# Gated linear attention and LoRA FFN in split fp32: scores, masks and projections placed after other products, norm weight folded into the output weights

## The edit

- Scores: of a head's two, the first stays behind P5, the second goes from behind P6 to behind P2. The first attend goes from behind P7 to behind P2, the second stays behind P4.
- Projections of position V0 go from behind P1, P5, P6, P2 to behind P6, P2, P7, P3.
- The norm weight multiplies the output weights (when they are split, on ScalarE and VectorE, one head at a time) and no longer the gated values. The high part of a gated value is now a copy on ScalarE (`gate_hi`); its low part stays on VectorE (`gate_lo`).
- In the lists of VectorE and ScalarE masks, gated values, joins and weight splits get other places, and the weights of the left side are split in other slots (one group a set later).
- Two of the four blocks of h that are loaded again for the second half go to the q/k buffer and not to the values' buffer.

```diff
-LEFT = [[(1, 0, "a"), (1, 1, "b"), (1, 2, "c"), (2, 0, "d"), (2, 1, "e")],
-        [(1, 2, "first")],
-        [(1, 0, "c"), (1, 1, "d")],
+LEFT = [[(1, 0, "a"), (1, 1, "b"), (1, 2, "c"), (2, 0, "d")],
+        [(1, 1, "first"), (1, 2, "a")],
+        [(1, 0, "c"), (1, 1, "e")],
         [(0, 2, "first"), (1, 0, "a"), (1, 1, "b"), (1, 2, "c")]
...
+def outs_from(n):
+
+    return P6 if n % 8 == V0 else P1
 
...
         tg_flat = tg[:, 0].rearrange("p h c n -> p (h c) n")
-        vt_flat = vt[:, :, :]
         h_b11, h_b12 = tg_flat[:, 0:2, :], tg_flat[:, 2:4, :]
-        h_b22, h_b21 = vt_flat[:, 0:2, :], vt_flat[:, 2:4, :]
+        h_b22, h_b21 = qk[:, 0], qk[:, 1]
...
-                if h is not None and j in (P5, P6):
-                    score(h, j - P5)
-                if outs and j < KH:
-                    project_out(*outs, j)
+                if h is not None and j == P5:
+                    score(h, 0)
+                if outs and 0 <= j - outs_from(n) < KH:
+                    project_out(*outs, j - outs_from(n))
                 if n in (V0, V1) and j < KH:
                     i = 8 + KH * (n - V0) + j
                     pe.wait_ge(mix_out, max(i - 1, 8))
                         pe.wait_ge(out_acc, KH * PAIRS)
                         pe.wait_ge(ones_set, 1)
                     sum_squares(j - P5, bank_out[j - P5])
-                if h is not None and j in (P7, P4):
-                    attend(h, int(j == P4))
+                if h is not None and j == P2:
+                    score(h, 1)
+                    attend(h, 0)
+                if h is not None and j == P4:
+                    attend(h, 1)
...
-                act.activation(wo_hi[:, :, :], raw_o[:, :, :], ACT.Copy).then_inc(wo_hi_done, 1)
+                act.wait_ge(ld_m[pair % 2], 16 * (pair // 2) + 16)
+                for i in range(2):
+                    act.activation(wo_hi[:, i, :], raw_o[:, i, :], ACT.Copy,
+                                   scale=mb[:, pair % 2, i, P:P + 1]).then_inc(wo_hi_done, 1)
...
+            def gate_hi(u):
+                h, c = u // 2, u % 2
+                pair = h // 2
+                act.wait_ge(t1_done, u + 1)
+                if pair > 0:
+                    act.wait_ge(out_done, KH * (2 * (pair - 1) + c + 1))
+                else:
+                    act.wait_ge(h_stored, 64)
+                if pair == PAIRS // 2:
+                    act.wait_ge(x1_done, 2 * CPH)
+                act.activation(go_hi[:, h % 2, c, :], t1[:, :], ACT.Copy).then_inc(goh_done, 1)
...
                 prepare(n, "first")
                 if n != SETS:
                     snap_copy(n, 0)
+                    if before is not None:
+                        gate_hi(2 * before + 1)
                     mixed_out(n, 0)
                     prepare(n, "a")
+                    if n == SETS - 1:
+                        right_hi(1, P1)
                     snap_copy(n, 1)
                 else:
                     for j in (P6, P2, P7, P3, P4):
                 mixed_out(n, 2)
                 prepare(n, "c")
                 if n == SETS - 1:
-                    right_hi(1, P1)
+                    right_hi(1, P5)
+                prepare(n, "d")
                 form(n, 0)
                 mixed_out(n, 3)
-                prepare(n, "d")
+                if h is not None:
+                    square(2 * h)
+                    gate_hi(2 * h)
                 form(n, 1)
                 prepare(n, "e")
-                if h is not None:
-                    square(2 * h)
                 form(n, 2)
                 form(n, 3)
 
...
             def out_lo(pair):
-                dve.wait_ge(wo_hi_done, pair + 1)
-                dve.tensor_tensor(wo_lo[:, :, :], raw_o[:, :, :], wo_hi[:, :, :].bitcast(F32),
-                                  ALU.subtract).then_inc(wo_lo_done, 1)
+                for i in range(2):
+                    dve.wait_ge(wo_hi_done, 2 * pair + i + 1)
+                    dve.scalar_tensor_tensor(out=wo_lo[:, i, :], in0=raw_o[:, i, :],
+                                             scalar=mb[:, pair % 2, i, P:P + 1],
+                                             in1=wo_hi[:, i, :].bitcast(F32), op0=ALU.mult,
+                                             op1=ALU.subtract).then_inc(wo_lo_done, 1)
...
                     dve.wait_ge(t_lo_done, 7 * (n // SETS) + 7)
                 if i == 0 and pos == V0:
                     wait(dve, o_done, n - V0)
+                if i == 1 and head_at(n) is not None:
+                    dve.wait_ge(s_done, 2 * head_at(n) + 2)
                 dve.tensor_tensor(dst, src, add, ALU.add).then_inc(joined, 1)
 
...
-            def gate_parts(u):
+            def gate_lo(u):
                 h, c = u // 2, u % 2
-                i, pair = h % 2, h // 2
-                norm = mb[:, pair % 2, i, P:P + 1]
-                if pair > 0:
-                    dve.wait_ge(out_done, KH * (2 * (pair - 1) + c + 1))
-                else:
-                    dve.wait_ge(h_stored, 64)
-                dve.wait_ge(t1_done, u + 1)
-                dve.tensor_scalar(go_hi[:, i, c, :], t1[:, :], norm, None, ALU.mult).then_inc(goh_done, 1)
                 dve.wait_ge(goh_done, u + 1)
-                dve.scalar_tensor_tensor(out=go_lo[:, i, c, :], in0=t1[:, :], scalar=norm,
-                                         in1=go_hi[:, i, c, :].bitcast(F32), op0=ALU.mult,
-                                         op1=ALU.subtract).then_inc(go_done, 1)
+                dve.tensor_tensor(go_lo[:, h % 2, c, :], t1[:, :], go_hi[:, h % 2, c, :].bitcast(F32),
+                                  ALU.subtract).then_inc(go_done, 1)
 
...
-            def added(n, k):
-                if outs_at(n):
-                    add_out(*outs_at(n), k)
+            def added(n, after):
+                if outs_at(n) and 0 <= after - outs_from(n) < KH:
+                    add_out(*outs_at(n), after - outs_from(n))
...
-                    gate(2 * before + 1)
+                    gate_value(2 * before + 1)
                 prepare(n, "first")
-                added(n, 0)
-                prepare(n, "a")
+                added(n, P1)
                 if h is not None:
                     mask(2 * h)
+                if before is not None:
+                    gate_lo(2 * before + 1)
+                prepare(n, "a")
                 if n == SETS + Q0:
                     scale_o(0, 0)
                     scale_o(0, 1)
-                added(n, 1)
+                if n == SETS - 1:
+                    right_lo(1, P1)
+                    right_sum(1, 0)
+                added(n, P5)
                 prepare(n, "b")
                 if n % 8 == Q0:
                     out_lo(n // 8 * 2)
-                if n % 8 == G01 and n % SETS:
+                if n % 8 == V0 and n % SETS > 8:
                     out_lo(n // 8 * 2 - 1)
-                if h is not None:
-                    mask(2 * h + 1)
-                added(n, 2)
+                added(n, P6)
                 prepare(n, "c")
                 if n == SETS + Q1:
                     add_x(1, 0)
                     add_x(1, 1)
                 join(n, 0)
-                added(n, 3)
+                if h is not None:
+                    mask(2 * h + 1)
+                added(n, P2)
                 prepare(n, "d")
+                if h is not None:
+                    gate_value(2 * h)
                 join(n, 1)
+                added(n, P7)
+                if h is not None:
+                    gate_lo(2 * h)
                 prepare(n, "e")
-                if h is not None:
-                    gate(2 * h)
+                join(n, 2)
+                added(n, P3)
                 if n == SETS - 1:
-                    right_lo(1, P1)
-                join(n, 2)
+                    right_lo(1, P5)
                 if n == SETS + V0:
                     mean(0, bank_out[0])
                 if n == SETS + V1:
                     add_x(0, 1)
                     scale_o(1, 0)
                     scale_o(1, 1)
-                if n == SETS - 1:
-                    right_sum(1, 0)
...
```

More of the change, by code:

```diff
@@ L367, in load_wo @@
                 if pair > 0:
-                    sp.wait_ge(wo_lo_done, pair)
+                    sp.wait_ge(wo_lo_done, 2 * pair)
                 sp.dma_start(raw_o[:, :, :], out_w[pair % 16]).then_inc(ld_wo, 16)
@@ L372, in load_misc @@
                 if pair >= 2:
-                    sp.wait_ge(go_done, 4 * (pair - 1))
+                    sp.wait_ge(masked, 4 * (pair - 1))
+                    sp.wait_ge(wo_lo_done, 2 * (pair - 1))
                 sp.dma_start(mb[:, pair % 2], misc[pair % 16]).then_inc(ld_m[pair % 2], 16)
@@ L414, in _ @@
                 if w == SETS + 2:
-                    sp.wait_ge(o_done, UPH - 1)
+                    sp.wait_ge(s_done, UPH)
                     for b in range(2):
-                        sp.dma_start(vt_flat[:, 2 * b:2 * b + 2, :], h_spill[2 + b]).then_inc(ld_h[1], 16)
```

(25 more changed lines are left out.)

## The program it belongs to

```python
# x: 64 sequences x 32 tokens x 512; 32 heads of 128; weights drawn per sequence by index
def attn_layer(x):
    h = einsum('bct,bcd->bdt', x, cond_weights[idx])        # mix the 32 tokens
    q, k, v = silu(h @ qkv_w.T)                             # per head
    # a sequence is one block of 32 tokens, so no state is carried between blocks
    scores = einsum('bhnd,bhmd->bhnm', q, k) * diag_decay
    attn = einsum('bhnm,bhmd->bhnd', scores, v)
    xf = attn * rsqrt(mean(attn**2, all heads) + 1e-5)
    gate = sigmoid(h @ gate_w.T)
    return (gate * (norm_w * xf)) @ out_w.T
x = x + attn_layer(x)
# then, in the second stage of the kernel, which the change does not touch:
x = x + (lora_ffn(x) @ (alpha * sign(weight_real)).T + bias)
```

## The kernel as it stood

| | us |
|---|---|
| median of 3 runs | 2620.49 (2620.39 to 2624.1) |
| profiled execution, its own time | 2619.25 |
| its span in the trace | 2617.4 |
| TensorE matmuls (PE) busy | 2438.4 (93%) |
| TensorE weight loads (PEld) busy | 2025.6 (77%) |
| VectorE (DVE) busy | 1570.6 (60%) |
| ScalarE (ACT) busy | 1038.2 (40%) |
| GpSimd (POOL) busy | 785.6 (30%) |

### Profiler output for the unedited kernel

One profiled execution on the slowest core, in us unless ns is written; L12 is line 12 of the kernel. 1 busy time (PEld: TensorE's weight loads), 2 busy tenths in 40 slices (PEclk: granted clock), 3 DMA queues, 4 the chain that ended last, 5 costly groups with the idle time before them and its releaser, 6 DMA issues.

```text
span 2617.4 us, 41354 instructions
## 1 busy us (share of the span) xinstructions
PE 2438.4 (93%) x16360; PEld 2025.6 (77%) x16360; DVE 1570.6 (60%) x2140; ACT 1038.2 (40%) x1759; POOL 785.6 (30%) x789
## 2 busy tenths in 40 slices
PE   5999999999999998899999999999998899999998
PEld 4787878787878776778777787878787788888887
DVE  5556565556565657665656556566556645555558
ACT  4534344444444443534443434344343422222223
POOL 5223233333233322233323323232332341111111
PEclk9999999999999999999999999999999899999999
DMA  3211111111111102211111111111112222112121
GB/s 122 73 43 51 35 51 51 43 43 45 50 53 33 60 26 100 82 53 33 57 47 43 43 43 51 35 51 48 46 43 101 97 59 59 57 53 57 53 71 73
DMA packets 98600, 146.39 MB, mean 56 GB/s; under 512 B 6768, under 2 KB 76784, under 8 KB 97520
## 3 DMA queue, kind: packets, MB, share of 16 engines
q1 hardware_dynamic: 90480, 119.93, 14.1%
q0 software_dynamic: 7936, 23.86, 3.1%
HBM read 135.38 MB, written 8.39 MB: 55 GB/s over the span
## 4 chain that ended last, share of the span: by engine, by line
PE 68%; DVE 16%; issue 10%; ACT 6%; DMA 0%; DVEq 0%; POOL 0%; ACTq 0%; SPq 0%
PE bank L348 21%; PE bank L350 20%; PE bank L349 20%; DVE t L1288 3%; DVE go_hi L1300 2%; DVE qk L1262 2%; ACT s_hi L946 2%; DVE s_lo L1240 2%; ACT sq L981 2%; PE bank L677 2%; PE bank L665 1%; DVE tg L1262 1%; PE bank L781 1%; DVE sm L1270 1%; DVE go_lo L1302 1%
## 5 line engine op out<-in xcount | busy, mean ns | idle before, releaser
L348 PE MATMUL bank<-t_hi,s_hi 128*128 128x512 f32 x1344 | 567.1, 422 | 23.8 <-DVE tg L1262 6.2
L349 PE MATMUL bank<-t_lo,s_hi 128*128 128x512 f32 x1344 | 539.0, 401 | 0.0
L350 PE MATMUL bank<-t_hi,s_lo 128*128 128x512 f32 x1344 | 538.7, 401 | 0.0
L1240 DVE TENSOR_TENSOR s_lo<-raw,s_hi 128x512 fp32r<-128x512 f32 (+1 forms) x384 | 333.7, 870 | 211.1 <-ACT s_hi L946 209.3
L490 POOL TENSOR_TENSOR sq_acc<-sq_acc,sq 128x512 f32<-128x512 f32 x124 | 159.7, 1288 | 707.2 <-ACT sq L981 707.2
L348 PEld LDWEIGHTS bank<-t_hi,s_hi 128*128 128x128 f32 x1344 | 260.8, 194 | 104.0 <-issue 16.4
L961 ACT ACTIVATE snap<-bank 128x512 f32<-128x512 f32 x384 | 230.0, 599 | 269.1 <-PE bank L350 268.3
L1315 DVE TENSOR_TENSOR acc<-acc,bank 128x512 f32<-128x512 f32 x240 | 163.1, 684 | 240.2 <-PE bank L350 240.2
L350 PEld LDWEIGHTS bank<-t_hi,s_lo 128*128 128x128 f32 x1344 | 260.3, 194 | 59.0
L474 POOL TENSOR_TENSOR raw<-raw 128x256 f32<-128x256 f32 x128 | 114.0, 891 | 613.9 <-DMA raw<-set_w_dram 613.8
L349 PEld LDWEIGHTS bank<-t_lo,s_hi 128*128 128x128 f32 x1344 | 261.8, 195 | 46.1
(11 more groups left out here) (135 smaller groups left out, 4570.6 us busy)
## 6 DMA issues: line engine op xcount, KB each, us to landing
raw<-set_w_dram SPq DMA_DIRECT2D x128, 512.0 KB, 3.8
raw_o<-out_w_dram SPq DMA_DIRECT2D x32, 512.0 KB, 4.4
fraw<-ffn_w_dram SPq DMA_DIRECT2D x33, 256.0 KB, 2.7
mb<-misc_dram SPq DMA_DIRECT2D x32, 129.0 KB, 4.1
acc<-x_tok_dram SPq DMA_DIRECT2D x4, 1024.0 KB, 6.2
xst<-x_t_dram SPq DMA_DIRECT2D x4, 1024.0 KB, 11.5
out_dram<-res SPq DMA_DIRECT2D x16, 256.0 KB, 2.0
h_spill_dram<-hst SPq DMA_DIRECT2D x4, 512.0 KB, 4.0
```

The lines of the kernel that those rows point to most:

```text
L348: pe.matmul(dst, w_h, x_h, start=first, stop=False, skip_group_check=open_bank)
L349: pe.matmul(dst, w_h, x_l, start=False, stop=False, skip_group_check=open_bank)
L350: return pe.matmul(dst, w_l, x_h, start=False, stop=last, skip_group_check=open_bank)
L1240: dve.tensor_tensor(s_lo[:, w % 2, GROUPS[g], :], raw[:, w % 2, GROUPS[g], :], s_hi[:, w % 2, GROUPS[g], :].bitcast(F32), ALU.subtract).th ...
```

## Expected

The prediction took TensorE to set the attention stage's time, with only its idle time winnable. From 2620.5 us it took 65 (masks), 20 (gated values), 5 (additions) and 5 (boundaries), added 5 (new waits): 2530.5 us, range 2507 to 2575.

## Timing with the edit

New time over old: 0.9479, so faster.

The changed kernel takes 2485.01 us (2484.51 to 2485.61, 3 runs) against 2620.49 us before: a ratio of 0.9479 (95% interval 0.9457 to 0.95), 135.5 us faster. The profiled execution took 2485.01 us, its span is 2483.2 us, 134.2 us shorter than before.

The account below looks back on a forecast made before the run.

Parts of the forecast that it names:

- waits for masks, gated values and additions: TensorE's waits in the attention stage, 71.8, 28.7 and 8.1 us; 65, 20 and 5 us of them were expected to go.
- New waits: Short new waits on TensorE were expected to give back about 5 us.
- the sum: Whole kernel: 2620.5 - 65 - 20 - 5 + 5 - 5 = 2530.5 us, from masks, gated values, additions, new waits, boundaries.
- only TensorE's idle time can be won: Attention stage: matmuls keep number and shapes, so only 105.1 us idle in two stretches, plus a little at the ends, can go.
- The step on the mask: Attention stage: second score one product behind the first and VectorE's gate first make the mask late; 65 of 71.8 us go.
- The step on VectorE's work: Moving the norm's scaling to ScalarE as a copy takes 103 us off VectorE and puts 81 us onto ScalarE.
- The rival: Gated value ahead of the join comes 2 us late in 64 heads: 128 us back, 2658 us; slower overall given 0.06.

## Review

### Why the prediction was wrong: right direction, a third too small

**The main cause.** The change made the kernel 135.5 us faster (2620.5 to 2485.0 us), and 82.2 us of that can be had from the lists of VectorE and ScalarE alone: in the sets with attention TensorE waited for what these two lists delivered. With only the weight splits reordered and the mask moved ahead of the gate's two split operations, and TensorE's program and the norm weight untouched, the kernel before took 2539.4 us. The largest single piece shown is the order of the weight splits (one group made a set later, and slot d's high part ahead of a form on ScalarE; the two were not run apart): done alone on the kernel before, it brought 56.5 us (2564.3 us), undone alone in the changed kernel it cost 35.1 us (2520.1 us). In the kernel before, a join on VectorE freed an activation on ScalarE, behind which ScalarE made the high part of a weight group, for whose low part VectorE then sat idle 1.22 us (G01) or 1.43 us (G23) ahead of its next join. VectorE waited 209.3 us in 134 such and similar waits before, 84.8 us in 71 after, and 133.3 us in 72 with the splits' order alone.

**What was right.** The prediction said faster, to 2530 us, because TensorE's waits for masks, gated values and additions would go. They went: 71.8, 31.9 and 8.5 us before over the whole span, none, 1.4 and 0.9 us after. New waits, put at 5 us, were larger, above all 20.0 us in 14 waits ahead of projections (at 511 us for the low part of the output weights). By idle time alone the prediction was close: TensorE's idle time fell by 83.4 us, where the sum had 90 us. That is luck in part, two misses that nearly cancel: the three waits fell by 109.9 us, and 26.5 us came back elsewhere.

**The step that failed: "only TensorE's idle time can be won".** The prediction took TensorE's busy time as fixed, since its matmuls keep their number and shapes, and so held that only idle time can go, 105.1 us in the two undisturbed stretches of the attention stage. But TensorE's busy time fell as well, by 50.8 us (2438.4 to 2387.6 us), with the same 16360 matmuls; by about as much, 45.5 us, the measured 2485.0 us lie below the predicted 2530.5. A group of 1344 matmuls of 128x512 took 422 ns each before and 408 ns after: in the kernel before the clock was granted at half behind some waits, and its mean was 0.980 before and 0.993 after. By these two means and the spans that is, as an estimate, some 35 us of the 50.8; what the rest was, no run shows. The Trainium skill, "Perfetto Trace Analysis", section "Identifying the Most-Contended Engine", says that the matmul busy share is no good measure of how close TensorE is to its limit, and gives pipelining as its reason; this trace agrees with the first for another reason, the 50.8 us of busy time that went with no matmul less. So idle time was no bound.

**But the clock was not the cause either.** When the waits for masks in the kernel before were filled with 270 unused matmuls, the granted clock rose to 0.990 and the time fell by only 4.8 us, to 2616.7 us: TensorE came earlier to the next join and waited there, 20.9 us in place of 6.2. The Trainium skill, "TensorE: Matmul & The Clock Gate", section "Terms", puts the penalty at the throttled time times one less the ratio of the clocks; by the two mean clocks that is, as an estimate from this page, some 26 us, and the measured 4.8 us decide. The slow matmuls were for the most part a wait in disguise: VectorE was not ready sooner.

**The step on the mask.** The prediction explained the late mask by the second score standing one product behind the first and by the gate ahead of it. Moving the mask ahead of the gate's parts alone took the masks' wait from 71.8 to 1.9 us and brought 3.6 us: 82.7 us were then waited for the join ahead of the last product. And with the second score put back to its old place, the changed kernel took 2490.6 us, 5.6 us more, with 0.5 us of waits for a mask. So the largest term of the sum, 65 us for the masks' wait, was right in that the wait goes, and wrong in that its time is won with it; the wait was only where a list that was too long first met TensorE.

**The step on VectorE's work.** Taking the norm's multiplication off VectorE was counted as 103 us of relief, with no term of its own in the sum. Putting the norm and the high part back on VectorE in the changed kernel added 55.3 us to its busy time (1435.4 to 1490.7 us) and cost 15.4 us (2500.4 us). So the relief was priced too high, as the scaling took 793 ns before and 551 ns put back, and most of what there was had fitted into VectorE's idle time.

**What was left out.** The order of the weight splits had no term in the prediction at all, though it is in the diff. The profile before showed 211.1 us of VectorE's idle time ahead of the low parts, 209.3 us of it behind ScalarE's high parts, and the chain that ended last lay for 16% of the span on VectorE.

**The rival.** The strongest way to slower was that the gated value ahead of the join would come late. It did not: between 100 and 1890 us of the changed kernel TensorE waits 4.5 us in 14 waits for joins of the gate, at most 0.3 us each, and 4.5 us in 3 waits for joins of q and k.

**Open.** From 2539.4 us, with mask and splits, to 2485.0 us, 54.4 us remain for the other parts: the norm's move and the second score account for 15.4 and 5.6 us when undone alone (the second hardly clear of the noise), but parts that lean on each other don't add up. The place of the first attend, the gated value ahead of the join and the output weights in V0 were not separated in the changed kernel. One more trip between the two engines got shorter there: VectorE's waits for ScalarE's square, ahead of the gated value, were 162.7 us in 112 waits before, 179.4 us in 126 with mask and splits, and 125.6 us in 64 with the whole change; no run moves the square and the gated value alone. The output weights' low part in V0, with V0's projections later, cost 33.6 us (2573.0 us) on top of mask and splits: V0's products then waited 39.2 us for a weight split that stands on VectorE behind the gate's high and low part. In the changed kernel's trace that split stands directly behind the gated value and is done when its product starts, which would explain why the same move does not cost this there; no run shows it.

### What to carry to other kernels

When a busy engine waits at several places for the same partner, add up the partner's whole list in that stretch, with its trips to a third engine, before you price the waits one by one; removing the first wait alone only moved it to the next (3.6 of 71.8 us won). Look in the list of the slower partner for an operation that waits for a third engine which in turn waits for the operation just before it, and move the third engine's part ahead. Neither a busy share nor a low granted clock says by itself what can be won: fill or remove it and measure.

### What the runs showed that was not expected

- The half clock behind a wait cost nearly nothing where another engine's list set the pace: with the waits filled the mean granted clock rose from 0.980 to 0.990, and the time fell from 2621.6 to 2616.7 us.
- VectorE's time for an operation went with what GpSimd did beside it. Between 100 and 2000 us of the kernel before, the scaling by the norm (128x512) took 0.48 to 0.49 us in the 4 cases with no GpSimd instruction beside it and 0.82 to 0.85 us in the 58 with one beside it nearly throughout; for the low part it was 0.75 us and 1.11 to 1.12 us. So the 917 ns of the low part before and the 755 ns after, with the plain subtraction, are means of two kinds and not the cost of the scalar operand alone.
- Two reorderings that brought 3.6 and 56.5 us alone brought 82.2 us together.
